# The turned input is added to the sums inside the first gather, and list D's scatters are dealt out anew around the layers

**Profiler page.** How to read it: one execution, slowest core, us unless ns; L and a number is a source line. 1 busy time by engine, 2 the same in 40 slices (tenths; PEclk the granted TensorE clock), 3 DMA queues, 4 the chain that set the end, 5 groups by cost and what they waited for, 6 DMA issues and landing times. The chain is left out here.

```text
span 14431.4 us, 158805 instructions
## 1 busy us (share of the span) xinstructions
PE 7588.0 (53%) x34855; PEld 5559.9 (39%) x34919; DVE 6539.3 (45%) x18932; ACT 1235.6 (9%) x3524; POOL 7427.6 (51%) x7692
## 2 busy tenths in 40 slices
PE   0002355534217877765655565556555655389946
PEld 0002344413115644444444444445444444234434
DVE  7237644402004555554444444444444444255574
ACT  0000000001001110001000100010001000133311
POOL 5772466643771045554666566656665666455400
PEclk9999776666558978887766776677667766599957
DMA  1000222211000132222333233323332333111202
GB/s 53 24 1 1 63 84 85 78 32 60 20 2 15 44 85 81 81 81 60 87 86 86 73 86 86 85 73 86 86 86 72 85 86 86 52 25 26 27 0 92
DMA packets 518770, 873.13 MB, mean 61 GB/s; under 512 B 180375, under 2 KB 355656, under 8 KB 517579
## 3 DMA queue, kind: packets, MB, share of 16 engines
q0 software_dynamic: 323968, 674.90, 17.9%
q1 hardware_dynamic: 194635, 196.60, 4.2%
HBM read 771.76 MB, written 105.62 MB: 61 GB/s over the span
## 5 line engine op out<-in xcount | busy, mean ns | idle before, releaser
L308 POOL DMA_INDIRECT p_layers_place<-nodesC,p_layers_idx x4160 | 3946.9, 949 | 2961.5 <-issue 1516.3
L393 PE MATMUL p_layers_bank<-p_layers_hots,p_layers_place 128*128 128x128 f32 x16640 | 3425.8, 367 | 2706.8 <-DVE agg L379 1584.1
L393 PEld LDWEIGHTS p_layers_bank<-p_layers_hots,p_layers_place 128*128 128x128 f32 x16640 | 2920.5, 261 | 3298.4 <-issue 1728.6
L379 DVE TENSOR_TENSOR agg<-agg,p_layers_bank 128x256 f32 x4160 | 1753.1, 421 | 2265.2 <-issue 1004.1
L369 DVE TENSOR_SCALAR p_layers_hots<-iota,p_msg_edges 128x128 f32<-128x128 f32 x3328 | 992.8, 365 | 750.3 <-issue 595.2
L308 POOL DMA_INDIRECT p_gather_rows<-xn,p_gather_idx x832 | 789.4, 949 | 836.6 <-ACT p_gather_idx L302 596.8
L263 POOL DMA_INDIRECT listC<-h x782 | 782.1, 1000 | 583.4 <-issue 242.3
L263 POOL DMA_INDIRECT listA<-h x782 | 848.7, 1085 | 344.4 <-issue 341.0
L393 PE MATMUL p_agg_bank<-p_agg_hot,p_gather_rows 128*128 128x128 f32 x3328 | 698.6, 379 | 601.7 <-DVE agg L379 337.7
L493 PE MATMUL p_ffn_y<-p_ffn_w,p_ffn_hid 128*128 128x256 f32 x2352 | 591.9, 412 | 773.4 <-issue 682.7
L393 PEld LDWEIGHTS p_agg_bank<-p_agg_hot,p_gather_rows 128*128 128x128 f32 x3328 | 611.5, 275 | 688.8 <-issue 416.6
(11 more groups left out here) (374 smaller groups left out, 7996.1 us busy)
## 6 DMA issues: line engine op xcount, KB each, us to landing
p_layers_place<-nodesC,p_layers_idx POOLq DMA_INDIRECT x4160
nodesC<-p_layers_place SPq DMA_DIRECT2D x24, 896.0 KB, 4.2
part_y<-rows SPq DMA_DIRECT2D x21, 896.0 KB
p_ffn_old<-part_y SPq DMA_DIRECT2D x21, 896.0 KB
p_gather_rows<-xn,p_gather_idx POOLq DMA_INDIRECT x832
p_ffn_acc<-x SPq DMA_DIRECT2D x14, 896.0 KB
x<-p_ffn_acc SPq DMA_DIRECT2D x14, 896.0 KB, 4.1
listA<-h POOLq DMA_INDIRECT x782
```

Of the source, the lines that this page charges most:

```text
L308: nc.gpsimd.indirect_dma_start(out=self.rows[s][:, u, :], out_offset=None, in_=self.table, in_offset=bass.IndirectOffsetOnAxis(ap=self.idx ...
L379: nc.vector.tensor_tensor(to, to, prod, ALU.add).then_inc(self.added[u], 1)
L393: ins = nc.tensor.matmul(self.bank[u][:, f * P:(f + 1) * P], self.g.rows[s][:, u, f * P:(f + 1) * P], self.hot[s][:, u, :], start=True, st ...
```

**Old kernel.**

| stage | scatters of C | scatters of D |
|---|---|---|
| `first_add` (p4) | 48 | |
| `first_ffn` (p5) | 160 | |
| `first_mixture` (p6), its norm | 138 | |
| `first_mixture` (p6), its layers | 436 | 130 |
| `messages` (p7), behind the gathers of layers 0 to 3 | | 58 each |
| `last_mixture` (p8), its norm | | 150 |

**Reference program.**

```
edge_index = stack([src, dst])                      # 100000 edges
xn = layernorm(x)
agg = segment_sum(xn[dst] * edge_weight, src)       # first gather
h = xn + agg                                        # "the turned input is added to the sums"
x = x + (relu(h @ W1 + b1) @ W2 + b2)               # first dense block
x = x + mixture of 8 experts(layernorm(x))
x = x + 5 message layers(layernorm(x), src, dst, edge_attr_4)
x = x + attention over 65536 edges that gates 4 experts(layernorm(x))
```

**Change tried.** The stage `first_add` is gone, and with it phase p4. Its work moves into the loop of `first_sums`: SP loads the tiles of `xn0` into two buffers, a new one each time a tile has been turned; PE makes the two transposes after the matmuls of each of the first 49 turns (its loop now has two turns to a pass); DVE adds the result after the sums of the turn, behind the same three waits that the message layers have. One PSUM tile takes the place of two.

The scatters: the 48 of list C that stood in `first_add` go to the mixture's layers (484 there). Of list D the mixture's layers keep 40 of 130; 60 go beside the norm of the message stage, 40 ahead of the gather of layer 0 (behind the clearing, ahead of the wait for the node table), 80 in place of 58 behind the gather of layer 0; 58 stay behind those of layers 1 to 3; the last norm has 118 instead of 150.

```diff
-PARTS_C = (48, 160, 138)
-PART_D, PER_D = 130, 58
+PARTS_C = (0, 160, 138)
+PART_D, NORM_D, FIRST_D, PER_D = 40, 60, 40, (80, 58, 58, 58)
...
     def pool(self, nc, pool):
         nc.gpsimd.memset(self.agge, 0.0).then_inc(self.edge_clear, 1)
-        at = PART_D
+        at = PART_D + NORM_D
+        self.scat.pool(nc, pool, at, at + FIRST_D)
+        at = at + FIRST_D
         for l in range(LAYERS):
...
             if l + 1 < LAYERS:
-                self.scat.pool(nc, pool, at, at + PER_D)
-                at = at + PER_D
+                self.scat.pool(nc, pool, at, at + PER_D[l])
+                at = at + PER_D[l]
...
 class AddTurned:
...
     def sp(self, nc, sp):
         def load(t, j, n):
-            sp.wait_ge(self.turned[j], START + n)
+            sp.wait_ge(self.turned, START + t - 1) if n is None else sp.wait_ge(self.turned, START)
             hold(sp)
             sp.dma_start(self.x[j], self.table[ds(t * P, P), :]).then_inc(self.here[j], 16)
...
+    def pe(self, nc, pe, i, j):
+        t = i * 2 + j
+        pe.wait_ge(self.here[j], i * 16 + 16)
+        pe.wait_ge(self.added, START + t)
+        hold(pe)
+        for f in range(FB):
+            ins = nc.tensor.transpose(self.turn[:, f * P:(f + 1) * P], self.x[j][:, f * P:(f + 1) * P],
+                                      self.sh.ident)
+        ins.then_inc(self.turned, 1)
+
+    def dve(self, nc, dve, t):
+        dve.wait_ge(self.turned, START + t + 1)
+        hold(dve)
+        to = self.sh.agg[:, :, ds(t * P, P)]
+        nc.vector.tensor_tensor(to, to, self.turn.rearrange("p (f n) -> p f n", f=FB), ALU.add).then_inc(self.added, 1)
...
         def first_sums(space):
...
+            add = AddTurned(space("add"), sh, xn0)
...
                     sp.dma_start(edges.rearrange("p c w -> p (c w)"), lanes(listA)).then_inc(here, 16)
+                    add.sp(nc, sp)
...
-                    a.dve(nc, dve, 0, False)
+                    def add_own(t):
+                        dve.wait_ge(a.added[U - 1], START + (t + 1) * S)
+                        add.dve(nc, dve, t)
+                        dve.wait_ge(add.added, START + t + 1)
+                    a.dve(nc, dve, 0, False, NT, add_own)
...
                     nc.tensor.sem_inc(g.used, AHEAD)
-                    with pe.Fori(0, g.turns) as i:
+
+                    def turn(i):
                         for s in range(S):
                             a.pe_set(nc, pe, i, s, False)
-
-        def first_add(space):
...
+                    with pe.Fori(0, NT // 2) as i:
+                        for j in range(2):
+                            turn(i * 2 + j)
+                            add.pe(nc, pe, i, j)
+                    turn(NT - 1)
+                    add.pe(nc, pe, NT // 2, 0)
+                    with pe.Fori(NT, g.turns) as i:
+                        turn(i)
...
+
+                    @block.gpsimd
+                    def _(pool):
+                        scatD.pool(nc, pool, PART_D, PART_D + NORM_D)
...
-                            scatD.pool(nc, pool, PART_D + (LAYERS - 1) * PER_D, E2T)
+                            scatD.pool(nc, pool, PART_D + NORM_D + FIRST_D + sum(PER_D), E2T)
```

More of the change, by code:

```diff
@@ L1645, in __init__ @@
         self.x = [sp.sb(f"x{j}", [P, D]) for j in range(2)]
-        self.turn = [sp.ps(f"turn{j}", [P, 512]) for j in range(2)]
+        self.turn = sp.ps("turn", [P, 512])[:, 0:D]
         self.here = [sp.sem(f"here{j}", dma=True) for j in range(2)]
-        self.turned = [sp.sem(f"turned{j}") for j in range(2)]
-        self.added = [sp.sem(f"added{j}") for j in range(2)]
-    def tiles(self, eng, body):
-        with eng.Fori(0, NT // 2) as i:
-            for j in range(2):
-                body(i * 2 + j, j, i)
-        body(NT - 1, 0, NT // 2)
+        self.turned, self.added = sp.sem("turned"), sp.sem("added")
@@ L1658, in sp @@
     def sp(self, nc, sp):
         def load(t, j, n):
-            sp.wait_ge(self.turned[j], START + n)
+            sp.wait_ge(self.turned, START + t - 1) if n is None else sp.wait_ge(self.turned, START)
             hold(sp)
             sp.dma_start(self.x[j], self.table[ds(t * P, P), :]).then_inc(self.here[j], 16)
-        self.tiles(sp, load)
-    def pe(self, nc, pe):
-        def turn(t, j, n):
-            pe.wait_ge(self.here[j], n * 16 + 16)
-            pe.wait_ge(self.added[j], START + n)
-            for f in range(FB):
-                ins = nc.tensor.transpose(self.turn[j][:, f * P:(f + 1) * P], self.x[j][:, f * P:(f + 1) * P],
-                                          self.sh.ident)
-            ins.then_inc(self.turned[j], 1)
-        self.tiles(pe, turn)
@@ L1675, in dve @@
-    def dve(self, nc, dve):
-        def add(t, j, n):
-            dve.wait_ge(self.turned[j], START + n + 1)
-            to = self.sh.agg[:, :, ds(t * P, P)]
-            nc.vector.tensor_tensor(to, to, self.turn[j][:, 0:D].rearrange("p (f n) -> p f n", f=FB),
-                                    ALU.add).then_inc(self.added[j], 1)
-        self.tiles(dve, add)
+        load(0, 0, 0)
+        load(1, 1, 0)
+        with sp.Fori(1, NT // 2) as i:
+            for j in range(2):
+                load(i * 2 + j, j, None)
@@ new lines, in sp @@
+        load(NT - 1, (NT - 1) % 2, None)
+    def pe(self, nc, pe, i, j):
[12 more added lines that the diff above has]
+        nc.vector.tensor_tensor(to, to, self.turn.rearrange("p (f n) -> p f n", f=FB), ALU.add).then_inc(self.added, 1)
@@ L2170, in last_mixture @@
             dense(space, ffn)
[L2172 to L2173 removed]
+        phases = [("p1", setup), ("p2", place_first), ("p3", first_sums), ("p4", first_ffn), ("p5", first_mixture),
+                  ("p6", messages), ("p7", last_mixture)]
         for name, build in phases[:last_phase]:
```

16 lines of the change are left out of this document (removed).

**After the run.** The kernel now needs 0.67% less time.

The changed kernel takes 14366.3 us, the median of 16 runs; the kernel before takes 14444.6 beside it, also 16 runs. The ratio is 0.9933, with a 95% interval from 0.9922 to 0.9944: 0.67% faster, 81 to 113 us of 14445 (the medians are 78 apart), where 108 were forecast. (One of the 16 runs, at 17485 us, was disturbed and is in no comparison.) The profiled executions lie closer together: 14378.4 against 14431.4 us of span, 53 us.

A forecast was written before the change was run, and what follows sets the result against it. No engine bounds the kernel as a whole; a scatter costs nearly its own length where TensorE has work. Terms -123 + 15 - 50 + 36 + 22 + 26 - 34 = -108 us: 14372 beside the median, range 14290 to 14440.

The forecast's parts named there:

- (a): Removed stage between first gather and first layer: it goes entirely, its loads cost nothing in the gather, -123 us.
- the list D part nets to zero: Scatter deal: (c) and (g) give 84 us back, (d), (e) and (f) take 84; the gain is the stage's own.
- (c): Mixture's layers: 48 list C scatters come, 90 of list D leave, 42 fewer at 1.353 x 0.88 us each, -50 us.
- (b): First gather: added transposes and add lengthen 49 turns by 0.3 us each, +15 us (0 to 38).
- Rival 3: First gather's loop is paced by the new step, transposes at 2.8 us per record: +151 us, 14631; chance 0.06.
- (d): Norm of the message stage: 60 scatters added, TensorE slow after one group at full pace, +36 us (+2 to +53).
- (e): Ahead of layer 0's first gather: 40 scatters beside the node rows, 88 records left after the stream, +22 us (0 to 45).
- (f): Behind layer 0: 80 scatters in place of 58, +26 us (20 to 28).
- (g): Last norm: 118 scatters in place of 150, -34 us (-28 to -40).
- Rival 1: Moved scatters are hidden in the message stage, (d) +2 and (e) 0: -164 us, 14316; chance 0.20.
- rival 2: The slow pace is dearer, (b) 38, (d) 53, (e) 45: -45 us, 14435, within 0.5%; chance 0.18.

The follow-up runs named there:

- the stage alone: The changed kernel with list D dealt out as before: 14401.1 us, ratio 0.9959 to the kernel before.
- the deal alone: The kernel before, its stage and 48 list C scatters kept, with the changed kernel's five places of list D: 14421.4 us, ratio 0.9977.
- the four that follow them: The stage alone, the deal alone, and the changed kernel with 60 or 40 list D scatters put back into the mixture's layers: 14401.1, 14421.4, 14395.3, 14382.1 us.
- the pause experiments: The changed kernel with scatters waiting for earlier blocks' landing, or scratch clearing between blocks; ratios to the kernel before 0.9319, 0.9900, 0.9260 and 0.9313.
- four kernels: The kernels before and after, the stage alone and the deal alone: mixture's layers 1273, 1327, 1387, 1448 us at 476, 524, 566, 614 scatters.

**Why the prediction was right, and where its terms were off.**

**The forecast mechanism held in the main**: the removed stage is a gain, less the price of scatters that lost their cover there. The stage went entirely (a), and the stage alone and the deal alone measured 59 and 33 us, where the expectations had 54 and 37. One sentence of the prediction is wrong by its own prices: that the list D part nets to zero and the gain is the stage's own. Its term (c) sets the 48 scatters of list C, which are the stage's cost (48 x 1.19 = 57), against the 90 of list D. Taken apart, its terms give -123 + 15 + 57 = -51 for the stage and -107 + 36 + 22 + 26 - 34 = -57 for the deal. The runs give the deal a third of the gain.

**The cause is wider than the prediction has it.** It speaks of TensorE's matmuls as slow, at 2.8 us per record. They are not: the records of a tile follow each other at once, the stops lie between the instructions, and ScalarE and VectorE have them too. The earlier trace rows had shown it already, with ScalarE late for tiles that were ready. The sum came out, because it prices stages by what the same stages took beside scatters; the account of why does not hold.

**(b)** +12 for +15 in the two profiles, and about nothing in the four that follow them, so the term was at most right and perhaps too large. The row nearer in kind, by the number of records, was the better guide than the row with the same waits. Rival 3 needed the transposes at 2.8 us a record; they took 0.27. Beside POOL's gathers TensorE isn't slowed as beside the scatters: they come in sets with waits between them, and after the pause experiments that is what one would expect, though it was not tried on the gathers.

**(c)** -60 for -50. I gave a scatter 1.353 x 0.88 = 1.19 us; the slope over four kernels is 1.264, so 6% of it was hidden and not 12. That makes 53 of the 60; the other 7 are within what these points scatter.

**(d)** +44 for +36. The first group passed at full pace, as reckoned, and of the one or one and a half more that I allowed the smaller passed: 14 records between 4885 and the stream's end at 4914. **(e)** +36 for +22 is the step that failed most: "it does about 100 before the stream is old enough". The stream is old enough after 18 to 20 us, not 30, and 45 records had been made by 4980; with 12 in the rest, 143 were left instead of 88. It lies between my estimate and the bound of 45. I had read the onset from one place and carried it over as a constant. It is not one: 18 to 20 us here, 29 in the norm, and more than 141 for VectorE beside list A's scatters. **(f)** +26, exact. **(g)** -36 for -34.

Rival 1 is refuted by the stages (the norm 123 for its 76, the node rows 97 for its 60), rival 2 in its sizes: (d) and (e) are 80 together, where it had 98 and the forecast 58, so a little over half way to it. What kept the sum of the terms near the forecast is (c), off by 10 to the other side, and that is luck as much as reckoning. The two profiles alone differ by 53 us, half of the forecast; it is the runs' 81 to 113 that bear it out.

**Not in the sum at all**: layer 0's gathers (+10) and the two lengths of a boundary (20 us each, up to 60 between two executions of one kernel). The second cannot be forecast for one execution, and it shows that "no difference" between unchanged stretches is not to be taken for granted where they run beside a stream.

**The skill's rule.** The Trainium skill, page "SBUF — State Buffer", section "SBUF: two separate sides", says that PE never waits for anyone on the engines' side and that a compute operation and a DMA can't slow each other. By that rule, carried over from single operations to stages, the message stage's norm would have stayed at 79 us, and the 138 scatters between the extremes would have changed the mixture's layers by nothing. The measurements are 123 us and 174.5. For single operations the trace agrees with the section: VectorE's L156 takes 1028 ns beside the unbroken stream and 1024 beside the broken one. What grows is the time between operations, and it can't be forecast from what the section says of ports.

**What to carry to other kernels.**

When an engine in the profile is slow beside another engine's unbroken stream, try to break the stream before dealing it out anew: a wait for the last block's landing, here once in six indirect transfers, was worth twelve times the whole change. And when an engine seems slow, look in order of time whether its instructions take longer or stand further apart, and whether other engines do the same: a busy share doesn't tell. A stage removed is worth its time less the full price of whatever it had been hiding, so count the hidden work at its price in the place that it moves to. And once a contention is gone, ask again which engine is last: the same move of scatters was then worth about 80 us for 33 (between two jobs, +-60), and the removed stage nothing.

**What the runs showed of the hardware that was not expected.**

- TensorE falls to 0.41 matmul records per us (from 3.44) beside POOL's unbroken indirect scatters of 1.265 us each, 18 to 29 us after the first. A gap of 1.4 us once in six or four issues removes TensorE's loss (787 and 795 us for 1327, with POOL's tail of 96 and 154 us behind them), once in eight removes half of it (1052, no tail).
- ScalarE and VectorE are slowed as well: VectorE's loop over list C takes 528 us for 160, with TensorE idle and the clock at 1.00. The instructions keep their lengths (1028 ns for 1024); they stand further apart, here a period of 2.80 us for a step of 1.03, and on other engines two or four such periods.
- The break need not be idle: 2.9 us of clearing a scratch tile once in eight do it (809 us, tail 162). Whether issuing or scatters on their way do the harm isn't settled by it.
- A wait that looks like more caution but never bites (the landing of the last block but one) does nothing (1327.4 us for 1327.1).
- The best spacing lies between: pausing more often costs POOL more than TensorE gains (ratio 0.926 with four, 0.913 with six, 0.932 with eight, the first and the last from one chip, the middle one from another).
